# A message-passing layer whose residual is stored into the output early and completed by adding transfers

## The chip, the core and the metric

The kernel runs on one core of a Trainium2 chip. The metric is the device time of one execution in microseconds; lower is better. Several executions are timed and their median stands for the kernel. One more execution is recorded by the hardware profiler, and every row in this document comes from such a record.

The engines go by the profile's names: PE (TensorE, matmul; PEld is its weight load), DVE (VectorE), ACT (ScalarE), POOL (GpSimd) and SP (SyncE, which issues most transfers). A name with q behind it is the engine's own sequencer. Each engine works through a program of its own, in order, and waits on semaphores for the others.

## What is computed

There are 50,000 nodes with 128 numbers each (`x`), and 25,000 edges with 32 numbers each. With `h = relu(layernorm(x))`:

```python
msg_input = concatenate([h[src], h[dst], edge_attr], axis=-1)
m = relu(relu(msg_input @ Wm1 + bm1) @ Wm2 + bm2)
agg = segment_sum(m, dst, num_segments=50000)
u = relu(concatenate([h, agg], axis=-1) @ Wu1 + bu1)
out = x + h + (u @ Wu2 + bu2)
```

All is float32. The edges are sorted by `dst`, and low node numbers have more edges than high ones.

## The kernel before

The program has two parts with a barrier between them.

**The first part** has 49 steps of 512 edges and 1,024 nodes each. SP loads the nodes (`xn`) and the edges, POOL gathers the two ends of each edge with indirect transfers (`xg`, line 258), DVE and ACT normalise, PE transposes and multiplies. Three things leave a step. The messages, already multiplied by the lower half of `Wu1`, stay in SBUF (`msgs`, 196 tiles of 128 edges). The product of h and the upper half of `Wu1`, with its bias (called `hu`), is stored from `ht` into `hu_scratch` in DRAM (line 224). And x + h + `b_out` is computed on DVE in `xh_o` (lines 372 and 378) and stored into `xh_scratch` in DRAM (line 226). The last steps of SP's program load the first four groups of both scratch tensors back (lines 124 and 127).

**The second part** has 98 groups of 512 nodes; the last group overlaps the one before it, so that only its new rows are stored. A group needs the edge tiles that contain its nodes: two at least (the regular ones, `n` = 0 and 1), and further ones between the two (`more`). A table of ranges says which; every engine loads four groups of it at a time into registers (line 617). For each tile:

- DVE makes a one-hot matrix `hot` of 128 edges by 512 nodes (line 657);
- ACT copies the tile's messages into a shorter float format, the high part (`high`, line 705);
- POOL subtracts the high part from the messages, the low part (`low`, line 637);
- PE multiplies low and high part by the one-hot and sums over the tiles in a PSUM bank (lines 744 and 745).

For each group, DVE adds the sum to `hu` (`add_w_h`, line 677; called the sum below, its operand `hu_i`); ACT applies relu (`u_of`, line 724, `u_t`); PE multiplies by `Wu2` (`outs`, line 773); DVE adds the result to the loaded x + h (`finish`, line 688, into `xh_o`); and SP stores it (line 571).

The order is written by hand, as one body per group and engine. In body g, DVE makes the one-hots of g, then the sum of g-2, then the finish of g-4. ACT makes the high parts of g, then `u_t` of g-2. POOL makes the low parts of g. PE makes the outs of g-3, then the sums of g. SP loads `hu` of g+1, loads `xh` of g, and stores the out of g-4. `hu_i`, `xh_i` and the out tiles have four slots each. DVE's and ACT's work on group g waits for PE's sum of g-4.

What matters in these bodies of the second part is who waits for whom. `u_of` waits for DVE's sum of the same group; DVE's sum waits for PE and for the loaded `hu`; the low parts wait for the high parts; DVE's one-hots wait for neither. An engine reaches an instruction only when those ahead of it in its own program have been issued.

Of the kernel before, what the change touches and what calls it, by code (L numbers as in the profile page):

```python
# [14 lines left out]
P = 128  # L15
N, E, D, DE = 50000, 25000, 128, 32
W = 4 * P
# [35 lines left out]
def build(nc, x, ends, dst_rows, dst_cols, edge_t, wm1, bm1, wm2, bm2, wu1, bu1, wu2, bu2, out):  # L53
    with ExitStack() as ctx:
# [11 lines left out]
        xh_d = nc.dram_tensor("xh_scratch", (GROUPS, P, W), F32).ap()  # L66
# [14 lines left out]
        hu_i, xh_i = sb("hu_i", [P, 4, W]), sb("xh_i", [P, 4, W])  # L81
# [26 lines left out]
        s_ldh = [sem(f"hu_loaded{i}") for i in range(4)]  # L108
        s_ldx = [sem(f"xh_loaded{i}") for i in range(4)]
# [3 lines left out]
        s_lo, s_lo_x = sem("low_parts_ready"), sem("more_low_parts_ready")  # L113
# [6 lines left out]
        s_out = [sem(f"out_stored{i}") for i in range(4)]  # L120


        def load_hu(sp, g, slot):
            sp.dma_start(hu_i[:, slot, :], hu_d[g]).then_inc(s_ldh[slot], 16)

        def load_xh(sp, g, slot):
            sp.dma_start(xh_i[:, slot, :], xh_d[g]).then_inc(s_ldx[slot], 16)


        with ExitStack() as one:  # L130
# [38 lines left out]
            def sync_1(sp):  # L169
# [383 lines left out]
        with ExitStack() as two:  # L553
# [4 lines left out]
            out_o = xh_o[:].rearrange("p a b w -> p (a b) w")  # L558
            p_agg, p_out = banks[0:4], banks[4:8]

            def sync_2(sp):
                for half in range(2):
                    sp.wait_ge(s_sto[half], 32 * ((STEPS + 1 - half) // 2))

                def store(g, slot):
                    sp.wait_ge(s_fin, g + 1)
                    if below(g, GROUPS - 1):
                        rows, of = out[bass.ds(g * W, W), :], out_o[:, slot, :]
                    else:
                        rows, of = out[NEW:N, :], out_o[(NEW - LAST) // 4:P, slot, :]  # L570
                    sp.dma_start(rows.rearrange("(p j) d -> p (j d)", j=4), of).then_inc(s_out[slot], 16)
# [11 lines left out]
                run_steps(sp, GROUPS + 4, 4, GROUPS, 4, body)  # L583
                for slot in range(4):
                    sp.wait_ge(s_out[slot], 16 * len(range(slot, GROUPS, 4)))

            class EdgeTiles:
# [23 lines left out]
                def visit(self, g, slot, regular, more):  # L611

                    eng = self.eng
                    if slot == 0:

                        n = 8 if below(g, GROUPS - 3) else 2 * (GROUPS - g)
                        eng.load(self.regs[0:n], ranges[0:1, bass.ds(g * 2, n)])  # L617
                    lo = eng.snap(self.regs[2 * slot], min_val=0, max_val=ET - 2)  # L618
                    hi = eng.snap(self.regs[2 * slot + 1], min_val=2, max_val=ET)
                    regular(lo, 2 * slot, 0)  # L620
                    with eng.If(hi > lo + 2):  # L621
                        more(lo + 2, 8 + slot, None)
                        with eng.If(hi > lo + 3):  # L623
                            with eng.Fori(lo + 3, hi, 4) as k:
                                more(k, 12, 0)
                                more(k + 1, 13, 0)
                                with eng.If(hi > k + 2):
                                    more(k + 2, 14, 1)
                                    more(k + 3, 15, 1)
                    regular(lo + 1, 2 * slot + 1, 1)  # L630

            def gpsimd_2(pool):
                tiles = EdgeTiles(pool, "pool")

                def body(g, slot, use):
# [11 lines left out]
                    tiles.visit(g, slot, regular, more)  # L647

                run_steps(pool, GROUPS, 4, GROUPS, 4, body)

            def vector_2(dve):
                tiles = EdgeTiles(dve, "dve")

                def onehots(g, slot):
# [5 lines left out]
                    def regular(k, at, n):  # L660
                        onehot(k, at).then_inc(s_hot, 1)

# [10 lines left out]
                def add_w_h(g, slot, use):  # L673
# [3 lines left out]
                    dve.tensor_tensor(hu_i[:, slot, :], p_agg[slot][:], hu_i[:, slot, :], ALU.add).then_inc(s_pre_u, 1)  # L677

                def finish(g, slot, use):
                    dve.wait_ge(s_o, g + 1)  # L680
                    dve.wait_ge(s_ldx[slot], 16 * use + 16)
                    if at_least(g, 4):
                        dve.wait_ge(s_out[slot], 16 * use)  # L683
                    elif not at_least(g, 1):

                        for half in range(2):
                            dve.wait_ge(s_sto[half], 32 * ((STEPS + 1 - half) // 2))
                    dve.tensor_tensor(out_o[:, slot, :], p_out[slot][:], xh_i[:, slot, :], ALU.add).then_inc(s_fin, 1)  # L688

                def body(g, slot, use):  # L690
                    if below(g, GROUPS):
                        onehots(g, slot)
                    if at_least(g, 2) and below(g, GROUPS + 2):
                        add_w_h(g - 2, (slot - 2) % 4, use - (slot < 2))
                    if at_least(g, 4):
                        finish(g - 4, slot, use - 1)

                run_steps(dve, GROUPS + 4, 8, GROUPS, 4, body)

            def scalar_2(act):  # L700
# [31 lines left out]
                run_steps(act, GROUPS + 2, 4, GROUPS, 4, body)  # L732

            def tensor_2(pe):
# [5 lines left out]
                def sums(g, slot):  # L740
                    to = p_agg[slot][:]
# [25 lines left out]
                def outs(g, slot):  # L767
                    to = p_out[slot]
# [8 lines left out]
                def body(g, slot, use):  # L777
                    if at_least(g, 3):
                        outs(g - 3, (slot - 3) % 4)
# [3 lines left out]
                run_steps(pe, GROUPS + 3, 8, GROUPS, 4, body)  # L783
# [38 lines left out]
```

## Time and profile before

| | us |
|---|---|
| median of 3 runs | 1094.21 |
| lowest and highest | 1083.83 and 1110.29 |
| profiled execution | 1094.58 |
| its span, first to last instruction | 1092.7 |

Busy time over the span, by the page: PE 762.1 us (70%), DVE 732.4 us (67%), POOL 556.1 us (51%), ACT 522.0 us (48%). The first part ends near 808 us, where all engines load the first ranges. A share over the whole span mixes the two parts, so a stretch inside one of them is the better view. Times in the rows are counted from the span's start. A row of the timeline that ends in x2 is two instructions of one kind in a row; the second number is the time from the start of the first to the end of the last. Neighbouring instructions of one engine overlap a little at their ends, so the distance between two starts is shorter than one duration.

### The profile page before, as it was taken

Reading aid. Unit: us, or ns where it says so; the run is one execution under the profiler, and the core shown is the slowest. Engines: PE = TensorE matmul, PEld = TensorE weight load, DVE = VectorE, ACT = ScalarE, POOL = GpSimd, SP = SyncE. Lnnn points to the kernel's source line nnn. Section 1 sums busy time; section 2 is a strip of 40 time slices with the busy share of each in tenths; the row PEclk is TensorE's granted clock in tenths of the full one; section 3 lists DMA queues with packets and bytes.
Section 4 is the critical chain, followed back from the end, with each engine's and each line's share of the span. In section 5 each row is a group of like instructions: output and inputs, shape, how many; then the busy total and the mean of one; then the engine's idle time right before and its main releaser. Section 6 shows DMA issues by size and latency. Waiting matters only on the chain. (4 is left out here: it accounts for less than half of the span.)

```text
span 1092.7 us, 19199 instructions
## 1 busy us (share of the span) xinstructions
PE 762.1 (70%) x3158; PEld 439.2 (40%) x3159; DVE 732.4 (67%) x2481; ACT 522.0 (48%) x1236; POOL 556.1 (51%) x732
## 2 busy tenths in 40 slices
PE   0655557575555856566676655576779999999998
PEld 0323223332222332323333322233345667677776
DVE  3563556665545666456566655456659999999998
ACT  0444445554344555445455544445655444444553
POOL 7643455444455444445554444554129766555553
PEclk9976878878788988678887887788889999999999
DMA  6242434443434444344444434344430678999999
GB/s 173 66 152 83 148 107 154 151 136 120 132 107 150 149 151 126 112 135 144 133 151 149 143 113 137 109 145 151 164 116 30 196 233 282 304 324 326 356 355 339
DMA packets 99723, 184.53 MB, mean 169 GB/s; under 512 B 15101, under 2 KB 16512, under 8 KB 99700
## 3 DMA queue, kind: packets, MB, share of 16 engines
q1 hardware_dynamic: 87156, 158.57, 42.5%
q0 software_dynamic: 12544, 25.72, 9.7%
q8 instruction: 6, 0.10, 0.0%
q14 instruction: 17, 0.14, 0.0%
HBM read 107.25 MB, written 76.98 MB: 169 GB/s over the span
## 5 line engine op out<-in xcount | busy, mean ns | idle before, releaser
L258 POOL DMA_INDIRECT xg<-x_in,ends_now x392 | 380.2, 970 | 132.0 <-issue 120.6
L637 POOL TENSOR_TENSOR low<-msgs,high 128x128 fp32r<-128x128 f32 x303 | 168.8, 582 | 147.0 <-ACT high L705 146.9
L508 PE MATMUL bank<-ht,w_uh 128*128 128x512 f32 x196 | 126.8, 733 | 104.4 <-ACT ht L453 93.7
L448 ACT ACTIVATE ht<-bank 128x512 f32<-128x512 f32 x196 | 108.1, 594 | 178.4 <-remote 158.8
L657 DVE TENSOR_SCALAR hot<-node,dst_f,minus_base 128x512 fp32r<-128x512 f32 x303 | 165.8, 599 | 12.0 <-issue 10.5
L517 PE MATMUL bank<-ht,w_src 128*128 128x512 f32 x98 | 67.8, 780 | 151.4 <-issue 105.1
L744 PE MATMUL bank<-hot,low 128*128 128x512 f32 x303 | 138.2, 456 | 12.4 <-POOL low L637 11.3
L441 ACT ACTIVATE zn<-xn,shift,rstd 128x128 f32<-128x128 f32 x343 | 141.5, 483 | 5.3 <-DVE shift L364 5.3
L349 DVE RECIPROCAL r<-sd 128x16 f32<-128x16 f32 x49 | 12.3, 252 | 193.0 <-ACT sd L457 176.4
L256 POOL COPY ends_now<-ends_all 128x16 int32 (+2 forms) x23 | 4.6, 198 | 248.0 <-PE bank L501 248.0
L745 PE MATMUL bank<-hot,high 128*128 128x512 f32 x303 | 121.1, 400 | 0.0
L724 ACT ACTIVATE u_t<-hu_i 128x512 f32<-128x512 f32 x98 | 61.9, 632 | 114.7 <-DVE hu_i L677 114.3
L508 PEld LDWEIGHTS bank<-ht,w_uh 128*128 128x128 f32 x196 | 35.9, 219 | 189.3 <-ACT ht L448 103.0
L773 PE MATMUL bank<-w_out,u_t 128*128 128x128 f32 x784 | 106.4, 279 | 3.8 <-ACT u_t L724 2.8
L773 PEld LDWEIGHTS bank<-w_out,u_t 128*128 128x128 f32 x784 | 99.7, 191 | 22.3 <-ACT u_t L724 9.5
L390 DVE TENSOR_SCALAR xg<-xg,mean,rstd 128x128 f32<-128x128 f32 x392 | 105.9, 347 | 0.0
L316 DVE BATCH_NORM_STATS2 bn<-xn 128x6 f32<-128x128 f32 x392 | 98.8, 277 | 0.0
L705 ACT ACTIVATE high<-msgs 128x128 fp32r x303 | 78.9, 301 | 32.2 <-PE bank L745 19.2
L501 PE MATMUL bank<-ident,xg 128*128 128x128 f32 x392 | 60.0, 285 | 47.9 <-remote 36.8
L453 ACT ACTIVATE ht<-bank,b_u 128x512 f32<-128x512 f32 x98 | 68.0, 694 | 41.5 <-PE bank L508 34.6
L744 PEld LDWEIGHTS bank<-hot,low 128*128 128x128 f32 x303 | 57.7, 191 | 64.0 <-issue 48.3
L321 DVE BATCH_NORM_STATS2 bn<-xg 128x6 f32<-128x128 f32 x392 | 80.4, 274 | 4.1 <-issue 4.1
(73 smaller groups left out, 1050.5 us busy)
## 6 DMA issues: line engine op xcount, KB each, us to landing
hu_scratch<-ht SPq DMA_DIRECT2D x49, 512.0 KB, 2.8
xh_scratch<-xh_o SPq DMA_DIRECT2D x49, 512.0 KB, 3.7
hu_i<-hu_scratch SPq DMA_DIRECT2D x98, 256.0 KB, 4.3
xh_i<-xh_scratch SPq DMA_DIRECT2D x98, 256.0 KB, 3.9
out<-xh_o SPq DMA_DIRECT2D x97, 256.0 KB, 3.9
xn<-x_in SPq DMA_DIRECT2D x48, 512.0 KB
xg<-x_in,ends_now POOLq DMA_INDIRECT x392
edge<-edge_t_in SPq DMA_DIRECT2D x49, 64.0 KB
```

The source lines that it names most:

```text
L258: pool.indirect_dma_start(xg[:, slot, t, :], None, x, bass.IndirectOffsetOnAxis(ap=ends_now[:, slot8, t:t + 1], axis=0)).then_inc(s_xg[slo ...
L316: dve.bn_stats(bn[:, slot % 2, 8 + t, :], xn[:, slot, t, :])
L321: ins = dve.bn_stats(bn[:, slot % 2, t, :], xg[:, slot, t, :])
L390: ins = dve.tensor_scalar(to, of, mean[:, slot % 2, t:t + 1], rstd[:, slot % 2, t:t + 1], ALU.subtract, ALU.mult)
L441: ins = act.activation(zn[:, prev % 2, t - 8, :], xn[:, prev, t - 8, :], ACT.Identity, bias=shift[:, prev % 2, t:t + 1], scale=rstd[:, pre ...
L448: act.activation(ht[:, prev % 2, q, :], p_tr[q][:], ACT.Relu).then_inc(s_ht, 1)
L508: pe.matmul(p_hu[:], w_uh[:], ht[:, slot % 2, 2 + n, :], start=True, stop=True).then_inc(s_hus, 1)
L637: return pool.tensor_tensor(low[:, at, :], msgs[:, k, :], high[:, at, :].bitcast(F32), ALU.subtract)
L657: return dve.tensor_scalar(hot[:, at, :], node[:], dst_f[:, bass.ds(k, 1)], minus_base[:, bass.ds(g, 1)], ALU.subtract, ALU.is_equal)
L744: pe.matmul(to, low[:, at, :], hot[:, at, :], start=start, stop=False, skip_group_check=True)
L745: return pe.matmul(to, high[:, at, :], hot[:, at, :], start=False, stop=stop, skip_group_check=True)
L773: ins = pe.matmul(to[:, j * D:(j + 1) * D], u_t[:, slot % 2, j * P:(j + 1) * P], w_out[:], start=True, stop=True)
```

## The change

In the first part, the store of x + h goes to the output itself; `xh_scratch`, `xh_i` and the loads of them are gone. Eight groups of `hu` instead of four are loaded ahead. In the second part the finish moves from DVE to ACT and becomes a plain copy from PSUM into tiles that were `ht` before (eight slots); it comes behind `u_of` in ACT's body. POOL then issues, for two groups at a time, a transfer that adds these tiles to what stands in the output. One of the two regular low parts of each group (`n` = 1) moves from POOL to DVE, behind the second one-hot.

```diff
@@ first part, SP
-                    if not below(s, STEPS - 1) and below(s, STEPS + 1):
+                    if not below(s, STEPS - 1):
                         for g in range(2 * (s - STEPS + 1), 2 * (s - STEPS + 2)):
                             load_hu(sp, g, g)
-                            load_xh(sp, g, g)
...
-                        sp.dma_start(xh_d[to].rearrange("g p f -> p g f"), xh_o[:, half]).then_inc(s_sto[half], 16)
+                        if below(s, STEPS + 2):
+                            sp.dma_start(out[bass.ds((s - 3) * 2 * W, 2 * W), :].rearrange("(h p j) d -> p h (j d)", h=2, p=P),
+                                         xh_o[:, half]).then_inc(s_sto[half], 16)
+                        else:
...
@@ second part, SP
-                    if at_least(g, 3) and below(g, GROUPS - 1):
+                    if at_least(g, 3) and below(g, GROUPS - 5):
                         sp.wait_ge(s_ut, g - 2)
-                        load_hu(sp, g + 1, (slot + 1) % 4)
-                    if below(g, GROUPS) and at_least(g, 4):
-                        sp.wait_ge(s_fin, g - 3)
-                        load_xh(sp, g, slot)
-                    if at_least(g, 4):
-                        store(g - 4, slot)
+                        load_hu(sp, g + 5, (slot + 5) % 8)
@@ second part, POOL
                     def regular(k, at, n):
-                        pool.wait_ge(s_hi, 2 * g + n + 1)
-                        part(k, at).then_inc(s_lo, 1)
+                        if n == 0:
+                            pool.wait_ge(s_hi, 2 * g + 1)
+                            part(k, at).then_inc(s_lo, 1)
...
+                    if below(g, GROUPS):
+                        tiles.visit(g, slot, regular, more)
+                    if slot % 2 == 1 and at_least(g, 5):
+                        add_to_out(g - 5, (slot - 5) % 8)
+
+                def add_to_out(g, slot):
+                    pool.wait_ge(s_fin, g + 2)
+                    if not at_least(g, 1):
+                        wait_for_stores(pool)
+                    if below(g, GROUPS - 2):
+                        pool.dma_start(out[bass.ds(g * W, 2 * W), :].rearrange("(h p j) d -> p h (j d)", h=2, p=P),
+                                       out_o[:, slot:slot + 2, :], accum_op=ALU.add).then_inc(s_out[slot // 2], 16)
+                    else:
...
@@ second part, DVE
                     def regular(k, at, n):
                         onehot(k, at).then_inc(s_hot, 1)
+                        if n == 1:
+                            dve.wait_ge(s_hi, 2 * g + 2)
+                            dve.tensor_tensor(low[:, at, :], msgs[:, k, :], high[:, at, :].bitcast(F32), ALU.subtract
+                                              ).then_inc(s_lo_v, 1)
...
-                    dve.tensor_tensor(out_o[:, slot, :], p_out[slot][:], xh_i[:, slot, :], ALU.add).then_inc(s_fin, 1)
...
-                    if at_least(g, 4):
-                        finish(g - 4, slot, use - 1)
@@ second part, ACT
                     if below(g, GROUPS):
                         high_parts(g, slot)
-                    if at_least(g, 2):
-                        u_of(g - 2, (slot - 2) % 4)
+                    if at_least(g, 2) and below(g, GROUPS + 2):
+                        u_of(g - 2, (slot - 2) % 8)
+                    if at_least(g, 4):
+                        finish(g - 4, (slot - 4) % 8, use - (slot < 4))
+
+                def finish(g, slot, use):
+                    act.wait_ge(s_o, g + 1)
+                    if not at_least(g, 1):
+                        wait_for_stores(act)
+                    if at_least(g, 8):
+                        act.wait_ge(s_out[slot // 2], 16 * use)
+                    act.activation(out_o[:, slot, :], p_out[slot % 4][:], ACT.Copy).then_inc(s_fin, 1)
@@ second part, PE
-                        pe.wait_ge(s_lo, 2 * g + n + 1)
+                        pe.wait_ge(s_lo if n == 0 else s_lo_v, g + 1)
```

`wait_for_stores` waits until all stores of the first part have landed. The bodies of the second part now repeat every 8 groups (ACT: 16) instead of every 4 (DVE and PE: 8).

## Rows read from the trace of the kernel before

**Rows 1.** Windows of the second part: stretch, its length, busy time (instructions) of each engine, granted clock, DMA share, GB/s
```profile
835.00:883.00 48.00, 46.90 (x224) 31.63 (x224) 48.00 (x88) 23.03 (x75) 36.68 (x64) 1.00 0.54 166
883.00:932.00 49.00, 46.02 (x247) 33.24 (x245) 49.00 (x88) 22.60 (x71) 29.72 (x54) 1.00 0.85 270
932.00:1079.00 147.00, 138.49 (x795) 106.41 (x795) 147.00 (x272) 72.87 (x208) 77.60 (x143) 1.00 0.99 339
```

**Rows 2.** Waits from 835 us on: who waited for whom, us in total, times, longest
```profile
ACT u_t L724 <- DVE hu_i L677: 114.3, 90, 3.5
```

**Rows 3.** Timeline of DVE in a group of two tiles: start, us, what
```profile
1057.56 0.67 DVE L677 TENSOR_TENSOR hu_i<-bank,hu_i 128x512 f32<-128x512 f32 x1
1058.16 0.67 DVE L688 TENSOR_TENSOR xh_o<-bank,xh_i 128x512 f32<-128x512 f32 x1
1058.76 0.98 DVE L657 TENSOR_SCALAR hot<-node,dst_f,minus_base 128x512 fp32r<-128x512 f32 x2
1059.67 0.67 DVE L677 TENSOR_TENSOR hu_i<-bank,hu_i 128x512 f32<-128x512 f32 x1
```

**Rows 4.** Timeline of ACT around the same group
```profile
1051.88 0.69 ACT L705 ACTIVATE high<-msgs 128x128 fp32r x3
1054.05 0.63 ACT L724 ACTIVATE u_t<-hu_i 128x512 f32<-128x512 f32 x1 [1.48 <-DVE hu_i L677]
1055.49 0.65 ACT L705 ACTIVATE high<-msgs 128x128 fp32r x2 [0.81 <-PE bank L745]
...
1058.27 0.63 ACT L724 ACTIVATE u_t<-hu_i 128x512 f32<-128x512 f32 x1 [1.08 <-DVE hu_i L677]
1058.81 0.49 ACT L705 ACTIVATE high<-msgs 128x128 fp32r x2
```

**Rows 5.** Timeline of DVE in the first part: two small differences and sums
```profile
408.68 0.20 DVE L332 TENSOR_TENSOR pair<-bn 128x32 f32<-128x32 f32 x1 [2.13 <-issue]
408.79 0.18 DVE L333 TENSOR_TENSOR diff<-bn 128x16 f32<-128x16 f32 x1
```

**Rows 6.** Timeline of ACT in the first part: evictions from PSUM, two and one
```profile
429.59 1.08 ACT L448 ACTIVATE ht<-bank 128x512 f32<-128x512 f32 x2
...
441.94 0.60 ACT L448 ACTIVATE ht<-bank 128x512 f32<-128x512 f32 x1 [4.29 <-remote]
```

**Rows 7.** Timeline of POOL around the group of rows 3
```profile
1055.97 0.88 POOL L637 TENSOR_TENSOR low<-msgs,high 128x128 fp32r<-128x128 f32 x2 [1.82 <-ACT high L705]
...
1059.27 1.21 POOL L637 TENSOR_TENSOR low<-msgs,high 128x128 fp32r<-128x128 f32 x2 [0.90 <-ACT high L705]
```

**Rows 8.** Timeline of DVE and of POOL in a group of five tiles
```profile
849.61 2.78 DVE L657 TENSOR_SCALAR hot<-node,dst_f,minus_base 128x512 fp32r<-128x512 f32 x5
...
850.14 2.99 POOL L637 TENSOR_TENSOR low<-msgs,high 128x128 fp32r<-128x128 f32 x5 [0.92 <-ACT high L705]
```

**Rows 9.** The page, costliest groups: the issues of the gather
```profile
L258 POOL DMA_INDIRECT xg<-x_in,ends_now x392 | 380.2, 970 | 132.0 <-issue 120.6
```

**Rows 10.** The page, DMA queues: packets, MB, share of 16 engines
```profile
q1 hardware_dynamic: 87156, 158.57, 42.5%
q0 software_dynamic: 12544, 25.72, 9.7%
```

**Rows 11.** Windows with the sums alone (line 677): DVE busy (instructions), clock, DMA
```profile
835.00:883.00 48.00, 8.80 (x13) 1.00 0.54 166
883.00:932.00 49.00, 11.37 (x17) 1.00 0.85 270
932.00:1079.00 147.00, 42.68 (x64) 1.00 0.99 339
```

**Rows 12.** Windows with the one-hots alone (line 657)
```profile
835.00:883.00 48.00, 34.89 (x64) 1.00 0.54 166
883.00:932.00 49.00, 30.34 (x54) 1.00 0.85 270
932.00:1079.00 147.00, 75.60 (x144) 1.00 0.99 339
```

More of the change, by code:

```diff
@@ L80, in build @@
         msgs = sb("msgs", [P, ET + SPARE, D])
-        hu_i, xh_i = sb("hu_i", [P, 4, W]), sb("xh_i", [P, 4, W])
+        hu_i = sb("hu_i", [P, 8, W])
         ht = sb("ht", [P, 2, 4, W])
@@ L106, in build @@
         s_sto = [sem(f"scratch_stored{i}") for i in range(2)]
-        s_ldh = [sem(f"hu_loaded{i}") for i in range(4)]
-        s_ldx = [sem(f"xh_loaded{i}") for i in range(4)]
+        s_ldh = [sem(f"hu_loaded{i}") for i in range(8)]
         s_hot, s_hot_x = sem("onehots_ready"), sem("more_onehots_ready")
         s_hi, s_hi_x = sem("high_parts_ready"), sem("more_high_parts_ready")
-        s_lo, s_lo_x = sem("low_parts_ready"), sem("more_low_parts_ready")
+        s_lo, s_lo_v, s_lo_x = sem("low_parts_ready"), sem("last_low_parts_ready"), sem("more_low_parts_ready")
         s_used = [sem(f"further_tiles_used{i}") for i in range(2)]
@@ L119, in build, with wait_for_stores @@
         s_fin = sem("out_ready")
-        s_out = [sem(f"out_stored{i}") for i in range(4)]
+        s_out = [sem(f"pair_added_to_out{i}") for i in range(4)]
+        def wait_for_stores(eng):
+            eng.wait_ge(s_sto[0], 32 * ((STEPS + 1) // 2) + 16)
+            eng.wait_ge(s_sto[1], 32 * (STEPS // 2))
         def load_hu(sp, g, slot):
             sp.dma_start(hu_i[:, slot, :], hu_d[g]).then_inc(s_ldh[slot], 16)
-        def load_xh(sp, g, slot):
-            sp.dma_start(xh_i[:, slot, :], xh_d[g]).then_inc(s_ldx[slot], 16)
         with ExitStack() as one:
@@ L225, in body @@
                         sp.wait_ge(s_xh, 2 * (s - 2))
[L226 removed]
+                        if below(s, STEPS + 2):
+                            sp.dma_start(out[bass.ds((s - 3) * 2 * W, 2 * W), :].rearrange("(h p j) d -> p h (j d)", h=2, p=P),
+                                         xh_o[:, half]).then_inc(s_sto[half], 16)
+                        else:
+                            sp.dma_start(out[NEW - W:NEW, :].rearrange("(p j) d -> p (j d)", j=4), xh_o[:, half, 0]
+                                         ).then_inc(s_sto[half], 16)
+                            sp.dma_start(out[NEW:N, :].rearrange("(p j) d -> p (j d)", j=4),
+                                         xh_o[(NEW - LAST) // 4:P, half, 1]).then_inc(s_sto[half], 16)
                 run_steps(sp, STEPS + 3, 4, STEPS - 2, 4, body)
@@ L557, in build @@
             u_t = sb("u_t", [P, 2, W], on=two)
-            out_o = xh_o[:].rearrange("p a b w -> p (a b) w")
+            out_o = ht[:].rearrange("p a b w -> p (a b) w")
             p_agg, p_out = banks[0:4], banks[4:8]
             def sync_2(sp):
[L562 to L571, printed above, removed]
+                wait_for_stores(sp)
                 def body(g, slot, use):
-                    if at_least(g, 3) and below(g, GROUPS - 1):
+                    if at_least(g, 3) and below(g, GROUPS - 5):
                         sp.wait_ge(s_ut, g - 2)
-                        load_hu(sp, g + 1, (slot + 1) % 4)
-                    if below(g, GROUPS) and at_least(g, 4):
-                        sp.wait_ge(s_fin, g - 3)
-                        load_xh(sp, g, slot)
-                    if at_least(g, 4):
-                        store(g - 4, slot)
-                run_steps(sp, GROUPS + 4, 4, GROUPS, 4, body)
-                for slot in range(4):
-                    sp.wait_ge(s_out[slot], 16 * len(range(slot, GROUPS, 4)))
+                        load_hu(sp, g + 5, (slot + 5) % 8)
+                run_steps(sp, GROUPS, 8, GROUPS - 5, 8, body)
             class EdgeTiles:
@@ L645, in more @@
                         part(k, at).then_inc(s_lo_x, 1)
-                    tiles.visit(g, slot, regular, more)
-                run_steps(pool, GROUPS, 4, GROUPS, 4, body)
+                    if below(g, GROUPS):
[10 more added lines that the diff above has]
+                    else:
+                        pool.dma_start(out[NEW - W:NEW, :].rearrange("(p j) d -> p (j d)", j=4), out_o[:, slot, :],
+                                       accum_op=ALU.add).then_inc(s_out[slot // 2], 16)
+                        pool.dma_start(out[NEW:N, :].rearrange("(p j) d -> p (j d)", j=4),
+                                       out_o[(NEW - LAST) // 4:P, slot + 1, :], accum_op=ALU.add
+                                       ).then_inc(s_out[slot // 2], 16)
+                run_steps(pool, GROUPS + 4, 8, GROUPS, 8, body)
+                for pair in range(4):
+                    count = len(range(pair, GROUPS // 2, 4)) + (1 if (GROUPS // 2 - 1) % 4 == pair else 0)
+                    pool.wait_ge(s_out[pair], 16 * count)
             def vector_2(dve):
@@ L676, in add_w_h @@
                     dve.wait_ge(s_ldh[slot], 16 * use + 16)
[L677 to L681, printed above, removed]
-                    if at_least(g, 4):
[L683 to L687, printed above, removed]
-                    dve.tensor_tensor(out_o[:, slot, :], p_out[slot][:], xh_i[:, slot, :], ALU.add).then_inc(s_fin, 1)
+                    dve.tensor_tensor(hu_i[:, slot, :], p_agg[slot % 4][:], hu_i[:, slot, :], ALU.add).then_inc(s_pre_u, 1)
                 def body(g, slot, use):
```

20 lines of the change are left out of this document (9 added, 11 removed).

## The prediction

> **What bounds the kernel now.** The page's slices show two halves: about 800 us of gathering and messages, then 284 us in which 98 groups of 512 nodes are summed and finished. I read the second half alone, since the first keeps its instructions. The windows come first [rows 1]: from 835 us on, DVE is busy for every microsecond of every stretch, PE for 138.5 of the last 147 us, ACT for half, POOL for half, and the 16 DMA engines reach 0.99. TensorE's granted clock stays at 1.00, its 2.4 GHz level, so the clock plays no part. The waits agree [rows 2]: ACT waits for DVE's sum (`hu_i`) in almost every group, 114.3 us in all. The timeline shows a turn of DVE in a group of two tiles [rows 3]: sum at 1057.56, finish at 1058.16, two one-hots from 1058.76, next sum at 1059.67: 0.60 + 0.60 + 0.91 = 2.11 us.
>
> **What ACT does in that turn** [rows 4]: `u_t` starts 0.71 after the sum starts, the two high parts follow 0.54 later and take 0.49, and then it waits 1.08 us for the next sum. Today this wait costs nothing, because DVE's next sum asks nothing of ACT's high parts of the same turn. The change ends that, and this decides my forecast.
>
> **The change part by part.** *First part.* The 49 stores of x + h go to `out` instead of a scratch tensor, with the same bytes in the same 2 KB rows on the same queue (the last as two issues), and eight `hu` loads stand where four `hu` and four `xh` loads stood. Zero; nothing needs hiding.
>
> *DVE* loses the finish (0.60 a group) and gains one low part. No row has a 128x128 difference on DVE. A 128x32 one lets the next start after 0.11 us [rows 5], a 128x512 one after 0.60 [rows 3]; on the straight line between them 128 columns take 0.11 + 96/480 x 0.49 = 0.21. DVE's own work in a two-tile turn falls to 2.11 - 0.60 + 0.21 = 1.72 us.
>
> *The new wait.* In group g, DVE's low part waits for ACT's second high part of g. ACT's program reaches it only behind `u_t` of g-3 and, new, the finish of g-5; that `u_t` waits for DVE's sum of g-3, which DVE makes just before the one-hots of g. Behind the waiting low part on DVE stands the sum of g-2, for which ACT waits in its turn. So sum, `u_t`, finish, high parts, low part, next sum become one circle, gone round once per group. Its length: sum to `u_t` 0.71, `u_t` to the next ACT instruction 0.54 [rows 4]; the finish from PSUM 0.48 (two such evictions end in 1.08, one lasts 0.60 [rows 6]); two high parts 0.49 [rows 4]; from a high part's end to the instruction that waits for it, its address computed after the wait, 0.17 (first high part 1058.81 plus 0.29, POOL's low part 1059.27 [rows 4, 7]); the low part 0.21. Together 2.60 us.
>
> *The shared memory path.* POOL's first low part starts in the same moments as DVE's. Where POOL's low parts run beside DVE's one-hots, five one-hots take 2.78 us instead of two in 0.98, so 0.60 for each further one against 0.45 [rows 3, 8]: 0.15 of stretch on 512 columns. On 128 columns I take a quarter, 0.04; ends 0 and 0.15. The turn is 2.64 us. Without the address step (0.04 for the hop, not 0.17) and without stretch it is 2.47; with the whole stretch 2.75. A third tile adds one high part, 0.20 [rows 4]; where five or more tiles keep DVE the longer one, the exchange of finish for low part still saves 0.39.
>
> *Register loads.* Every fourth group ACT loads tile ranges ahead of its high parts: `u_t` at 1054.05, high parts at 1055.49, so 1.44 instead of 0.54, and 0.65 instead of 0.49 for the pair [rows 4]. The finish now fills 0.48 of that gap; between 0 and 0.58 is left, and I take 0.3, as the load can be issued while the finish runs.
>
> *POOL* loses 98 low parts, off the path, and gains 50 issues, one for two groups and two for the last pair. In its queue low parts of the next group stand behind each issue, and the issue behind ACT's finish. The nearest row is the gather issue, 0.97 us for 128 rows [rows 9]. For 256 rows I take twice that; ends 0.97 and 3.9 (two reads and one write each instead of one and one, doubled again for doubt). In two turns, 5.28 us, POOL's two low parts take at most 1.21 [rows 7], so 4.07 is free, and PE needs those low parts only for a sum two turns later. Zero; beyond 4.07 us POOL would be next.
>
> *DMA.* SP loses 94 `xh` loads inside the second part and 98 stores. Late in the part 339 GB/s went at 0.99 [rows 1], so about 342 at most: a group's three passes of 262 KB need 2.30 us, one pass 0.77, which is as full as DVE. The new group has a load and an adding store. As one pass it makes 1.53 us; reading both operands, two passes, 2.30; at the gather queue's price per byte (9.7% for 25.72 MB against 42.5% for 158.57 MB, 1.41 times [rows 10]) 2.93. I take two passes: under 2.64, hidden by the circle. At 2.93 the late groups lose another 0.3 each.
>
> *The end.* After the last finish POOL issues two transfers, about 1.9 us at the gather's price [rows 9], where SP issued one store, and the landing is an adding one. I take +2.5, ends 0 and +4.
>
> **The sum**, by stretches with their groups (one sum each) [rows 11] and one-hots [rows 12]:
> - 932 to 1079: 64 groups with 144 one-hots, so 16 third tiles: 64 x 2.64 + 16 x 0.20 = 172 against 147: +25.
> - 883 to 932: 17 groups, 54 one-hots: 17 x 2.64 + 20 x 0.20 = 49 against 49: 0.
> - 835 to 883: 13 groups bound by DVE itself: 13 x -0.39 = -5.
> - register loads in 16 of the late groups: +5. The end: +2.5.
>
> That is +27.5 on the profiled execution's own 1094.58 us (span 1092.7), which stands at the median of 1094.21: **1122 us**. With the low ends (turn 2.47, no loads, no end) the sum is +14 - 3 - 5 = +6, 1101; with the high ends (2.75, loads 0.58) +32 + 2 - 3 + 9 + 4 = +44, 1139.
>
> **Rivals.**
>
> *POOL's low part holds DVE's back whole.* Its low part starts 0.17 after the first high part and lasts about 0.46 (two in 0.88 [rows 7]); DVE's could start 0.20 later and would wait 0.26: turn 2.86, +39 + 4 - 2 + 5 + 2.5 = +48, **1143**. Against it: in [rows 8] both sides are stretched, neither is held for all of the other. The Trainium skill, "SBUF — State Buffer", section "Who interferes with whom", states the rule behind this: a DVE instruction with two SBUF inputs contends with a GpSimd one that reads SBUF, and the second to issue blocks. The stretch of [rows 8] bears out the contention, not a full block. Chance 0.12.
>
> *The new transfers bind.* If an adding store costs four passes, a group needs 5 x 0.77 = 3.85 us: 64 x 3.85 - 147 = +99, and 17 x 3.85 - 49 = +16: about **1210**. It decides from 2.4 passes on (2.64 / 0.77 less the load). An issue on POOL of 7 us would give a turn of about 4.1, more still. For it: the queue is full today; against: nothing shows an adding row as slower than its bytes. Chance 0.15.
>
> *Faster: the circle does not close*, because the high parts are ready when DVE gets to its low part. That needs it to be shorter than DVE's 1.72 us, 0.9 less than I add up. Then DVE and the transfers share the bound, about 1.9 us a turn: 64 x 1.9 + 16 x 0.5 - 147 = -17, 883 to 932 at 1.9 + 0.5 a third tile -7, the first groups -5, end +2.5: -27, **1068**. For it: DVE is the only engine that is full, and loses a net 0.39 us a group. Against: the order of both programs fixes the circle. Chance 0.08.
>
> *It trades evenly*: the finish and the high parts lie closer together than these rows, and the loss late equals the gain early, time near 1094. Chance 0.05.
>
> **Chances and range.** My forecast has 0.60, of which 0.20 lies under +2% (1116); 2% either way is about what a measurement of this kernel can tell from no change. Faster by over 2%: 0.08. Within: 0.20 + 0.05 = 0.25. Slower: 0.40 + 0.12 + 0.15 = 0.67. The range goes from my low end 1101 up through the block to a light case of binding transfers, 1160; outside are the faster case, the even one and most of the transfers' case.
>
> **What would show it.** In the late stretch DVE no longer full, idle before the low part with ACT's high part as releaser, about 0.9 us per group; sums 2.6 to 2.8 us apart where 2.11 stood; ACT busy for about two thirds and no longer waiting 1.08 us for the sum; DVE's low part near 0.3 us long (0.45 if POOL blocks it); POOL's issues under 4 us; the DMA share under 0.95. Sums nearer than 2.3 us would break the circle; a DMA share at 1.0 or DVE waiting on sums would put the bound in the transfers or POOL.

## The result: slower, by 47 to 57 us where 27.5 were forecast

The changed kernel takes **1150.03 us** (median, 1144.46 to 1156.08), the kernel before beside it 1102.56 us (1083.83 to 1110.29): 47 us by the medians. The ratio compares fast runs alone, four of the ten of the kernel before (1083.83 to 1100.05), and is 1.0509, interval 1.0451 to 1.0567, which makes 56 us. The spans of the two profiled executions, 1092.7 and 1149.6 us, lie 56.9 apart. The direction held and the time lies inside the range of 1101 to 1160, but the difference is about twice the forecast one.

I read the two traces against each other by the starts of VectorE's (DVE's) sums, one for each of 98 groups, and cut them where the prediction's stretches end [rows 11]: 13 turns early, 17 in the middle, 63 late, 4 last; ahead of them the start (from the first load of tile ranges to the first sum), behind them the end (from the last sum to the end of the span). All in us, worked out from the profiled executions:

| kernel | start | early 13 | middle 17 | late 63 | last 4 | end | second part |
|---|---|---|---|---|---|---|---|
| before | 26.9 | 50.7 | 47.8 | 145.4 | 7.2 | 6.0 | 284.1 |
| after | 26.0 | 53.6 | 49.8 | 175.9 | 7.5 | 15.8 | 328.5 |
| difference | -0.9 | +2.9 | +2.0 | +30.5 | +0.3 | +9.8 | +44.4 |
| predicted | 0 | -5 | 0 | +25 and +5 | 0 | +2.5 | +27.5 |

So the second part holds 44.4 us. The late stretch came out as forecast; the early one and the end did not. The other 12.5 us between the two spans lie in the first part (808.6 us before, 821.1 after), which the prediction put at zero and which is taken up in the last experiments.

The windows of the changed kernel (columns as in [rows 1]) show the late bound gone from where it was:

```profile
835.00:883.00 48.00, 43.81 (x191) 27.83 (x191) 47.06 (x86) 24.21 (x80) 32.10 (x57) 1.00 0.34 72
883.00:932.00 49.00, 44.13 (x235) 33.79 (x235) 44.21 (x87) 28.95 (x85) 30.22 (x47) 1.00 0.80 163
981.00:1030.00 49.00, 39.31 (x224) 30.79 (x224) 37.05 (x76) 27.96 (x75) 22.28 (x32) 1.00 0.90 186
```

In place of the 1.00 of [rows 1], DVE is busy for 37.05 of 49 us, in which 18 sums start: 12 us idle, 0.66 a group. TensorE has 39.31, ScalarE (ACT) 27.96, GpSimd (POOL) 22.28, the DMA engines 0.90. Nothing is full, and the clock stays at its 2.4 GHz level: a closed chain sets the pace. The waits from 835 us to the last sum name its links (who waits for whom, us in total, times, longest):

```profile
ACT u_t L727 <- DVE hu_i L693: 118.3, 95, 4.1
POOL out L649 <- ACT ht L743: 106.7, 45, 2.9
PEld bank L757 <- POOL low L627: 55.9, 42, 2.2
DVE low L676 <- ACT high L708: 31.8, 60, 0.8
```

ACT waits for the sum as it did in [rows 2], 1.25 us each time; new is the fourth line, DVE waiting for ACT's high part. The second and third are the ones the prediction made little of: POOL stands 2.4 us before each issue, until ACT's finish is done, and TensorE then waits for POOL's low parts.

The timeline shows three places, in picked lines: two early groups, two late turns, and the end.

```profile
870.24 0.93 ACT L708 ACTIVATE high<-msgs 128x128 fp32r x4
870.65 1.20 POOL L649 DMA_DIRECT2D out<-ht  x1 [2.55 <-ACT ht L743]
871.67 1.90 POOL L627 TENSOR_TENSOR low<-msgs,high 128x128 fp32r<-128x128 f32 x4
871.77 1.96 DVE L676 TENSOR_TENSOR low<-msgs,high 128x128 fp32r<-128x128 f32 x1
873.66 0.67 DVE L693 TENSOR_TENSOR hu_i<-bank,hu_i 128x512 f32<-128x512 f32 x1
...
880.48 2.11 POOL L627 TENSOR_TENSOR low<-msgs,high 128x128 fp32r<-128x128 f32 x4
...
881.29 3.87 DVE L669 TENSOR_SCALAR hot<-node,dst_f,minus_base 128x512 fp32r<-128x512 f32 x5
...
1054.78 0.68 DVE L693 TENSOR_TENSOR hu_i<-bank,hu_i 128x512 f32<-128x512 f32 x1
1055.50 0.63 ACT L727 ACTIVATE u_t<-hu_i 128x512 f32<-128x512 f32 x1 [1.22 <-DVE hu_i L693]
1056.03 0.58 ACT L743 ACTIVATE ht<-bank 128x512 f32<-128x512 f32 x1
1056.51 0.50 ACT L708 ACTIVATE high<-msgs 128x128 fp32r x2
1057.15 0.29 DVE L676 TENSOR_TENSOR low<-msgs,high 128x128 fp32r<-128x128 f32 x1 [0.78 <-ACT high L708]
1057.27 1.20 POOL L649 DMA_DIRECT2D out<-ht  x1 [2.55 <-ACT ht L743]
1057.36 0.68 DVE L693 TENSOR_TENSOR hu_i<-bank,hu_i 128x512 f32<-128x512 f32 x1
...
1059.09 0.50 ACT L708 ACTIVATE high<-msgs 128x128 fp32r x2
...
1059.56 0.46 POOL L627 TENSOR_TENSOR low<-msgs,high 128x128 fp32r<-128x128 f32 x1 [0.51 <-ACT high L708]
...
1059.73 0.44 DVE L676 TENSOR_TENSOR low<-msgs,high 128x128 fp32r<-128x128 f32 x1 [0.38 <-ACT high L708]
...
1060.09 0.68 DVE L693 TENSOR_TENSOR hu_i<-bank,hu_i 128x512 f32<-128x512 f32 x1
...
1133.80 0.69 DVE L693 TENSOR_TENSOR hu_i<-bank,hu_i 128x512 f32<-128x512 f32 x1 [0.64 <-PE bank L758]
...
1136.69 0.60 ACT L743 ACTIVATE ht<-bank 128x512 f32<-128x512 f32 x1 [0.34 <-PE bank L786]
1137.59 0.91 POOL L652 DMA_DIRECT2D out<-ht  x1 [0.24 <-ACT ht L743]
1138.16 1.24 POOL L654 DMA_DIRECT2D out<-ht  x1
```

**Late.** From the sum at 1054.78 to the next at 1057.36 every start follows from the one before: 0.72 to `u_t`, 0.53 to the finish, 0.48 to the high parts, 0.50 for the two, 0.14 to DVE's low part, 0.21 to the sum: 2.58 us, the circle of the prediction. In that turn POOL waits for the finish and starts its issue, and makes no low part. In the next, to 1060.09, its low part runs beside DVE's, which takes 0.44 instead of 0.29: 2.73.

**Early.** POOL waits for the finish, issues for 1.20 us, and then makes the four low parts that piled up in one go. DVE's low part, issued 0.10 later, lasts 1.96 us, the length of the whole burst, and the sum comes after it. This is the only one of the 98 low parts that is held so long. In two more of the early turns one one-hot is held behind such a burst instead, for 1.58 us (among the five from 881.29) and 1.61, and in a fourth turn DVE waits 0.80 us for TensorE, which has waited 1.05 for a low part of POOL's. These four turns of five tiles last 4.68 to 5.14 us, the other six 3.46 to 3.97.

**End.** The last finish is done at 1137.3, 3.5 us after the last sum. The issues last until 1139.4, and the last transfer lands 8.0 us after its issue began:

```profile
out<-ht POOLq DMA_DIRECT2D x1, 168.0 KB, 8.0
```

That is the issue of the last rows (kilobytes, us to landing). Behind the landing at 1146.2 POOL's closing drain (the sequencer's DRAIN instruction) runs from 1146.31 to 1149.32, 0.2 us before the end of the span.

### The profile page after: what moved, and what is told of

Same layout as the page of the kernel before. It is cut to its first block and busy times, and to the rows that moved or that the text cites. A ratio compares the mean times of both kernels' runs of the same rounds, so it can differ in the third digit from the quotient of the medians.

```text
span 1149.6 us, 18616 instructions
## 1 busy us (share of the span) xinstructions
PE 770.3 (67%) x3158; PEld 454.0 (39%) x3159; DVE 712.3 (62%) x2481; ACT 567.2 (49%) x1334; POOL 559.7 (49%) x684
## 5 line engine op out<-in xcount | busy, mean ns | idle before, releaser
L513 PE MATMUL bank<-ht,w_uh 128*128 128x512 f32 x196 | 132.1, 762 | 97.4 <-ACT ht L458 88.3
L669 DVE TENSOR_SCALAR hot<-node,dst_f,minus_base 128x512 fp32r<-128x512 f32 x303 | 169.0, 610 | 32.9 <-issue 28.1
L627 POOL TENSOR_TENSOR low<-msgs,high 128x128 fp32r<-128x128 f32 x205 | 126.3, 696 | 75.3 <-ACT high L708 73.6
L649 POOL DMA_DIRECT2D out<-ht x48 | 58.1, 1211 | 112.3 <-ACT ht L743 109.8
L786 PEld LDWEIGHTS bank<-w_out,u_t 128*128 128x128 f32 x784 | 103.8, 194 | 10.0 <-ACT u_t L727 1.1
```

Source lines behind the costliest of these rows:

```text
L513: pe.matmul(p_hu[:], w_uh[:], ht[:, slot % 2, 2 + n, :], start=True, stop=True).then_inc(s_hus, 1)
L627: return pool.tensor_tensor(low[:, at, :], msgs[:, k, :], high[:, at, :].bitcast(F32), ALU.subtract)
L669: return dve.tensor_scalar(hot[:, at, :], node[:], dst_f[:, bass.ds(k, 1)], minus_base[:, bass.ds(g, 1)], ALU.subtract, ALU.is_equal)
L786: ins = pe.matmul(to[:, j * D:(j + 1) * D], u_t[:, slot % 2, j * P:(j + 1) * P], w_out[:], start=True, stop=True)
```

## Experiments

Theory: the late turn is the circle of the prediction, and what was missed is POOL's issue: its bursts early, its transfers at the end. Rivals: the adding itself, the low part's place on DVE whatever ACT does ahead of it, or the first part.

**ACT finishes first.** The finish of g-5 is put ahead of `u_t` of g-3 in ACT's program, so it fills ACT's wait for the sum and leaves the circle.

```
+                    if at_least(g, 4):
+                        finish(g - 4, (slot - 4) % 8, use - (slot < 4))
                     if at_least(g, 2) and below(g, GROUPS + 2):
                         u_of(g - 2, (slot - 2) % 8)
-                    if at_least(g, 4):
-                        finish(g - 4, (slot - 4) % 8, use - (slot < 4))
```

> The changed kernel, with ACT's finish of g-4 put ahead of u_t of g-2 in its body, so that it lies outside the circle (sum, u_t, high parts, low part, next sum) and in ACT's 1.08 us of waiting. The circle theory: the late turn of 2.57 to 2.74 us loses the finish's 0.48 and comes to 2.1 to 2.3, some 82 groups x 0.48 = 39 us less, about 1110. If the adding transfers or POOL's issues set the turn, nothing changes: 1145 to 1155.

Measured: 1115.59 us, ratio 1.0181 (1.01 to 1.0263). The late stretch falls from 175.9 to 155.3 us, 0.33 a turn. An exchange of two instructions on an engine that is busy 57% of the time takes back 31 us of the second part (297.8 against 328.5), 20.6 of them late: the circle is what set the late pace. The gain is short of the 39 us expected. Two-tile turns without a register load average 2.34 us, above the expected 2.1 to 2.3, as DVE's low part now starts while one of POOL's runs in 97 of the 98 groups (51 in the changed kernel), and lasts 0.44 us by the median (0.29 there).

```profile
1027.64 0.63 ACT L727 ACTIVATE u_t<-hu_i 128x512 f32<-128x512 f32 x1 [0.87 <-DVE hu_i L693]
1028.17 0.49 ACT L708 ACTIVATE high<-msgs 128x128 fp32r x2
1028.57 0.58 ACT L743 ACTIVATE ht<-bank 128x512 f32<-128x512 f32 x1
```

The lines are ACT's timeline in that kernel: the finish stands behind the high parts, which start 0.53 us after `u_t` (1027.64 to 1028.17) where the changed kernel has 1.01 (1055.50 to 1056.51). The end, 13.8 us, stays long.

**POOL takes the low part back.** The second tile's low part returns to POOL; the finish stays on ACT behind `u_t`, the adding transfers stay.

```
-                        if n == 0:
-                            pool.wait_ge(s_hi, 2 * g + 1)
+                        pool.wait_ge(s_hi, 2 * g + n + 1)
                         part(k, at).then_inc(...)
```

> The changed kernel, with the second low part back on POOL. The circle theory: DVE then waits for nothing that ACT makes in the same turn, its own work is 1.51 us, and the turn falls to what the transfers (about 2.1) or PE allow: about 1105 (1095 to 1115). If the adding transfers set the turn: 1145 to 1155. If POOL's issues ahead of its low parts set it, POOL has more to do now: slower than 1150.

Measured: 1098.33 us, ratio 0.9999 (0.995 to 1.0049). Late 133.6 us, below the 145.4 of the kernel before: with DVE's wait for ACT gone and the finish off DVE. The late and middle turns gain 11.8 and 2.7, the early turns and the end lose 2.2 and 9.6: the gain of the finish's move pays for POOL's adding transfers, and no more.

**Both.** ACT finishes first, and POOL makes both low parts: the two edits above together.

> Both edits: the finish ahead of u_t, and the second low part on POOL. The circle theory: each edit alone opens the same circle, so both together give no more than the better of the two, about 1100 to 1110. If they were two separate costs their gains would add, about 1065 to 1075.

Measured: 1080.9 us, ratio 0.9869 (0.9827 to 0.9911), and in a later series 0.9896 (0.9857 to 0.9935); the second part of that series' profile is 264.2 us against 284.1 before. This lies between the two forecasts. The exchange on ACT still gains 16.7 us beside the other edit (280.9 to 264.2), where it gained 30.7 alone: the two gains overlap in part, and I had expected them to overlap in full. The waits from 835 us to the last sum point to a reason, first those of the kernel with the low part back on POOL, then those with both:

```profile
POOL out L648 <- ACT ht L738: 32.2, 26, 3.2
```

```profile
POOL out L648 <- ACT ht L738: 1.9, 3, 0.8
```

With POOL making both low parts, its wait for a late finish stands ahead of them; an early finish takes that wait away.

**Plain stores by POOL.** `accum_op` is dropped; the outs overwrite x + h.

> The changed kernel, with POOL's transfers storing instead of adding, so that the outs overwrite x + h in the output. The circle theory: the turns stay at 2.57 to 2.74, the DMA share of the late stretch falls from 0.9 to about 0.6, and only the end gets shorter: 1138 to 1150. If the adding itself sets the turn: towards 1105.

Measured: 1132.51 us, ratio 1.0327 (1.0252 to 1.0402). Late turns hardly move (172.9 against 175.9), the end comes down from 15.8 to 12.1, the early turns from 53.6 to 51.7. The DMA share from 981 to 1030 us is 0.59 where it was 0.90. The issue's price falls as well; the first line is from the page of the changed kernel, the second from this one's:

```profile
L649 POOL DMA_DIRECT2D out<-ht x48 | 58.1, 1211 | 112.3 <-ACT ht L743 109.8
```

```profile
L649 POOL DMA_DIRECT2D out<-ht x48 | 35.0, 730 | 112.6 <-ACT ht L742 112.6
```

An adding issue takes 1.21 us, a plain one of the same 256 rows 0.73. Adding costs 9 us of the second part, 3.0 of them late, which is 0.05 a turn: it does not set the late turn.

**Stores by SyncE.** The same plain stores, behind the same waits, issued by SyncE.

```
-                    if slot % 2 == 1 and at_least(g, 5):      (POOL's loop)
+                    if slot % 2 == 1 and at_least(g, 5):      (SP's loop, behind load_hu)
                         add_to_out(g - 5, (slot - 5) % 8)
```

> The changed kernel with the outs written by plain stores that SyncE issues at the same places and behind the same waits; GpSimd issues no transfer in the second part, and x + h is overwritten instead of added to. Theory (GpSimd's issue of 1.2 us, behind its wait for the finish, holds back its low parts in the early groups and its transfers lengthen the end, but the late turn is the circle): groups of five tiles come down from 4.06 to about 3.6 us a turn (11 of them, -5 us); the end behind the last sum comes down from 15.8 to about 7 us (-9); the two-tile turns stay at 2.7 us (51 of them, +28 over the kernel before). Sum: some 28 to 30 us over the kernel before, ratio 1.025 to 1.03. Rival (the issue costs nothing, only the adding did): as the kernel with plain stores by GpSimd, ratio 1.033, end 12 us. Rival (GpSimd's issue also sets the late turn): two-tile turns fall to 2.5 us and the ratio to under 1.02.

Measured: 1134.6 us, ratio 1.0318 (1.022 to 1.0416). In the profile each of the theory's numbers holds: five-tile turns 3.63 us on average against 4.06, the end 7.2 against 15.8, two-tile turns 2.76 against 2.74. The second part is 30.0 us over that of the kernel before, at the upper end of the forecast 28 to 30; the ratio is a little over it and does not separate this kernel from the one with plain stores by POOL, but the turns do. The five-tile group on DVE, with no issue on POOL:

```profile
858.97 2.61 DVE L668 TENSOR_SCALAR hot<-node,dst_f,minus_base 128x512 fp32r<-128x512 f32 x5
861.50 0.54 DVE L675 TENSOR_TENSOR low<-msgs,high 128x128 fp32r<-128x128 f32 x1
```

The low part is held for 0.54 us; the longest of all 98 in this kernel is 0.58, where the changed one has 1.96.

**The low part alone.** The kernel before, with only the second tile's low part moved to DVE.

```
+                        if n == 1:
+                            dve.wait_ge(s_hi, 2 * g + 2)
+                            dve.tensor_tensor(low[:, at, :], ...).then_inc(s_lo_v, 1)
```

> The kernel before with one edit: the second tile's low part of each group on VectorE, as in the changed kernel; the finish stays on VectorE and the stores stay plain. Theory (the long turn of 2.74 us is a closed circle of sum, ACT's u_t, finish, two high parts and the low part): without the finish in it the circle is 2.1 us, and VectorE's own work binds instead, one-hots 0.53 x 2, low part 0.3 to 0.45, sum 0.6 and finish 0.6, so 2.45 to 2.6 us a two-tile turn against 2.19 in the kernel before: 51 x 0.27 to 0.42 and about as much on 31 three-tile turns, +20 to +30 us, ratio 1.02 to 1.03, end unchanged at 6 us. Rival (putting the low part on VectorE behind ACT's high part is what costs, whatever stands ahead of it on ACT): turns of 2.74 us or more and a ratio of 1.035 or over. Rival (the low part hides in VectorE's idle time): turns of 2.2 us, ratio 1.0.

Measured: 1147.4 us, ratio 1.0404 (1.0302 to 1.0505), a second part of 330.5 us where the whole change has 328.5: more than expected. The ratio is the one that the first rival gave (1.035 or over), but the turn is neither rival's: 2.63 us with two tiles, 3.29 with three. DVE's timeline there, and a window of the late turns:

```profile
1047.59 0.68 DVE L683 TENSOR_TENSOR hu_i<-bank,hu_i 128x512 f32<-128x512 f32 x1
1048.19 0.67 DVE L694 TENSOR_TENSOR xh_o<-bank,xh_i 128x512 f32<-128x512 f32 x1
1048.79 1.25 DVE L659 TENSOR_SCALAR hot<-node,dst_f,minus_base 128x512 fp32r<-128x512 f32 x2
1049.97 0.28 DVE L666 TENSOR_TENSOR low<-msgs,high 128x128 fp32r<-128x128 f32 x1
1050.17 0.68 DVE L683 TENSOR_TENSOR hu_i<-bank,hu_i 128x512 f32<-128x512 f32 x1
```

```profile
932.00:1079.00 147.00, 125.55 (x650) 83.76 (x649) 140.54 (x274) 59.14 (x171) 40.90 (x71) 1.00 0.86 270
```

No line shows a wait: 0.60 + 0.60 + 1.18 + 0.20 = 2.58 us of DVE's own work, and DVE is busy for 140.54 of 147 us. The circle without the finish, by the steps of the changed kernel's trace 2.58 - 0.48 = 2.10 us, is shorter and lies under it; DVE waits 4.5 us in all for ACT's high parts here, 31.8 in the changed kernel. The mechanism of the theory holds; its size was short, as the two one-hots take 1.25 here and 0.98 in [rows 3]. The low part on DVE costs about the same in two arrangements for two reasons: here DVE is full, in the change it waits for ACT.

**A later issue.** On the kernel with both edits, POOL issues each pair one group later.

```
-                    if slot % 2 == 1 and at_least(g, 5):
-                        add_to_out(g - 5, (slot - 5) % 8)
+                    if slot % 2 == 0 and at_least(g, 6):
+                        add_to_out(g - 6, (slot - 6) % 8)
```

> The kernel with both mends (ACT finishes ahead of u_t; GpSimd takes the second low part back), and GpSimd's issue of a pair moved one group later, so that the finish that it waits for is a whole group old. Theory (GpSimd's wait for the finish and the issue behind it make bursts of low parts that hold VectorE's one-hots for 1.5 to 2 us in the early groups): five-tile turns from 3.64 to 3.4 us, three-tile turns from 2.5 to 2.4, two-tile turns at 1.88; 3 to 6 us under the kernel with both mends, ratio to the kernel before 0.98 to 0.985. Rival (the issue itself, not its wait, makes the bursts): the same as the kernel with both mends, 0.987.

Measured: 1093.94 us, ratio 0.9934 (0.9887 to 0.9982), second part 271.6 us: 7 us more than without the delay, and five-tile turns of 3.85 us instead of 3.67. A miss: the wait was down to 1.9 us in all already, so little was left to gain from it. I take it that what remains of the bursts comes from the issue itself, as a low part that comes due while it lasts is late wherever the issue stands; the next experiment bears on that. Why this kernel loses 7 us is not shown.

**Half as many issues.** On the kernel with both edits, one adding transfer for four groups, but for the last six.

```
+                    if slot % 4 == 3 and at_least(g, 7) and below(g, 96):
+                        add_to_out(g - 7, (slot - 7) % 8, 4)
```

> The kernel with both mends (ACT finishes ahead of u_t; GpSimd takes the second low part back), and GpSimd issues one adding transfer for four groups instead of two, but for the last six groups: half as many issues. Theory (the issue itself keeps GpSimd from its low parts, which then come in a burst and hold VectorE; issuing earlier or later does not help, fewer issues do): if one issue of four groups takes 1.8 us (0.91 for one group and 1.2 for two in the trace), 23 issues take 42 us where 46 took 55; five-tile turns from 3.64 to about 3.5, 2 to 5 us under the kernel with both mends, ratio to the kernel before 0.98 to 0.985. Rival (what counts is GpSimd's total work, and a longer issue makes longer bursts): no gain, 0.987 or a little over.

> The kernel with both mends once more, beside the one with issues of four groups on the same chip: ratio 0.983 to 0.991 to the kernel before, as in its first runs.

Measured on one chip: 1093.49 us, ratio **0.9821** (0.9781 to 0.986), and the kernel with both edits 1101.56 us, 0.9896 (0.9857 to 0.9935). The issues cost less than expected: the 25 on this line, 23 of them for four groups, average 1.31 us. Five-tile turns are 3.45 us against 3.67, the second part 260.5 against 264.2. This is the fastest version, 1.8% under the kernel before. What it runs into next shows in a late window, with the DMA engines' share the last column but one:

```profile
932.00:980.00 48.00, 48.00 (x299) 41.75 (x298) 47.58 (x82) 37.93 (x104) 36.53 (x64) 1.00 1.08 241
```

In this stretch DVE, TensorE and the transfers are all full.

**The first part.** The kernel before with x + h kept in the output's rows, and the kernel before unchanged.

```
-                        sp.dma_start(xh_d[to].rearrange("g p f -> p g f"), xh_o[:, half])...
+                        sp.dma_start(out[bass.ds((s - 3) * 2 * W, 2 * W), :].rearrange(...), xh_o[:, half])...
-            sp.dma_start(xh_i[:, slot, :], xh_d[g])...
+            sp.dma_start(xh_i[:, slot, :], out[bass.ds(g * W, W), :].rearrange(...))...
```

> The kernel before with x + h kept in the output's rows instead of a scratch tensor: the first part stores it there, as in the changed kernel, and the second part loads it from there. The prediction put the first part's edit at zero, and the second parts of the kernels so far explain 3 to 6 us less than their ratios show. Theory (zero, the first part only scatters from run to run): ratio 0.995 to 1.005. Rival (the stores into the output cost the first part something): ratio 1.005 to 1.01, that is 5 to 10 us, and a first part over 812 us.

> The kernel before, unchanged, as a measure of the scatter: ratio 0.996 to 1.004; its first part in the profile between 805 and 820 us if that part scatters by itself, where both profiles of this first part so far had 809 and 815.

Measured: 1.0031 (1.0003 to 1.006) and 1.0018 (0.9988 to 1.0047), which do not differ clearly from each other; the stores into the output cost 0.6% at most, 7 us. The unchanged kernel's first part was 808.6 us in the profile shown and 827.4 in this one, where the one through the output had 826.5. So the first part of one and the same program scatters between profiles by more than the 12.5 us by which the changed kernel's profile differs there. The whole edit of the first part, with its eight loads of `hu`, can be set beside the unchanged one within one series: 815.2 us in the kernel with SyncE's stores, 814.9 in the one with the low part alone. The edit costs nothing that these runs can tell; why the changed kernel's own profile is 12.5 us longer there stays open. The forecast of 805 to 820 us for the unchanged one was too narrow.

## Why the prediction fell short

Two steps failed, both on POOL's issue: it was put at zero while the groups run, as hidden in POOL's free time, and at +2.5 us at the end, by its issue alone. The circle held.

**The circle: right in mechanism and size.** It was forecast at 2.60 us without stretch and read as 2.58 in the trace. The late stretch cost 30.5 us, where +25 and +5 for register loads were summed. Inside, two errors cancel. The stretch is 0.15 us in the turns in which POOL's low part runs beside DVE's (27 of 38 late two-tile turns without a load, 2.74 us on average) and 0 in those where POOL issues (11, 2.57), where I took 0.04 throughout. A third tile costs less than the 0.20 taken: ten such turns average 2.78, against 2.69 with two. Register loads cost 2.96 against 2.69 in 10 turns of two tiles and 3.27 against 2.78 in 5 of three, 0.34 on average, where 0.3 was taken.

**The end: the term that failed most.** +9.8 for +2.5. I priced the issue and left the landing at "an adding one". It was the landing that grew: four adding transfers are under way together, the last lands 8.0 us after its issue began, at 1146.2, and POOL's drain of 3.0 us follows. With plain stores from POOL the last lands after 2.9 us, and the drain lasts 4.2. SyncE's plain stores give 7.2 us in all, so 8.6 of the 9.8 belong to POOL's adding transfers. Plain ones from POOL give 12.1: 3.7 are the adding, 4.9 the issuing from POOL with its drain.

**The early groups: +2.9 for -5.** The step "bound by DVE itself" failed, and with it the zero for POOL. DVE loses the finish, but POOL's issue, which I hid in POOL's free time, is not hidden in groups of five and more tiles: there [rows 8] show POOL's low parts at 2.99 us beside DVE's 2.78, so an issue of 1.2 us for two groups has no cover there. Its low parts come late and in a burst, and hold DVE or the sums. With SyncE's plain stores, without issue and adding, the same 13 turns take 48.7 us: 4.9 of the 7.9 belong to POOL's adding issues. The rest is the difference between -2.0 and the forecast -5. The low part lasts 0.50 us there on average, where 0.21 from start to start was taken, and the first two of the 13 turns of the kernel before hold no finish that could be saved.

**The middle**: +2.0 for 0. The sum counted register loads in the late groups alone. The five middle turns with a load take 15.9 us where they took 12.8 before, +3.0; the other twelve take 1.0 less. The misses, 7.3 + 7.9 + 2.0, make the 17 us between 44.4 and 27.5; the first part's 12.5 come on top in the profiled spans.

**The rivals.** *POOL holds DVE back whole* had its mechanism right and its price wrong; that its 1143 lies nearest to the time is luck. In the trace, of 51 of DVE's low parts that start while one of POOL's is running, 43 end 0.13 to 0.17 us after the end of a POOL low part. In 30 of these it is the last of POOL's row, and one is the 1.96 us one, behind four. In the other 21 DVE's is done, after 0.55 us at most, while POOL's row goes on. So DVE is held to the end of a POOL instruction, and only the last 0.15 of its own 0.29 is left to do; I had priced the hold by start to start, 0.26, and in every turn. The Trainium skill's "SBUF — State Buffer", section "Who interferes with whom", says that the second to issue blocks. The trace agrees in these 43 overlaps. A single one costs 0.15 us here, the one burst that holds to its end 1.7. I read [rows 8] as against a full hold, and there one-hots are stretched, not a low part with two inputs in SBUF. *The new transfers bind* did not come: the share is 0.90. But it was near. From the page's queue of POOL's transfers (packets, MB, share of 16 engines),

```profile
q0 software_dynamic: 25856, 51.32, 24.0%
```

less the gather's 9.7% of a 1092.7 us span [rows 10], the 25.6 MB of added rows cost, by estimate, 24.0% x 1149.6 x 16 - 9.7% x 1092.7 x 16 = 2718 us of engine time, 106 a MB. A MB on the hardware queue before took 42.5% x 1092.7 x 16 / 158.57 = 46.9 [rows 10]. So an adding store makes 2.3 passes, where I took 2 and put the point of decision at 2.4. *The circle does not close* is what the kernel with both edits makes of it: its 63 late turns take 125.7 us, 2.00 each, in the later series.

**What would show it.** Sums 2.6 to 2.8 apart, issues under 4 us and a DMA share under 0.95 held. DVE's idle time was 0.66 a group instead of 0.9, ACT's share 57% instead of two thirds. One sign was wrong: ACT still waits for the sum, 1.25 us each time where 1.08 was to go. In the prediction's own circle ACT must wait, from the end of its high parts over DVE's low part and sum to the next `u_t`: 0.14 + 0.21 + 0.72 = 1.07 us in the first late turn. The low part at 0.44 us was named as the sign of a full hold, and it was one.

## What to carry to other kernels

Moving work to an idle engine is priced by the order of that engine's program: trace every new wait back to what produces it, and if the chain returns to its start, the chain's length is the new turn, however idle all its engines are. When a circle is found, ask which of its instructions can stand elsewhere in its engine's queue: here one exchange was worth 31 us. Cost an issue on a compute engine in the busiest groups, not the average ones, and cost the last transfer by its landing and what follows it, not by its issue.

## What was not expected of the hardware

- An adding transfer of 256 rows of 2 KB takes GpSimd 1.21 us to issue, a plain one 0.73; a lone adding one of 128 rows 0.91, and issues that are mostly of 512 rows average 1.31, so most of the price is there once per issue.
- DVE's loads of tile ranges last a median of 1277 ns in the changed kernel and 598 where SyncE stores (name, count, ns least/median/most). POOL's issues alone do not explain it: the median is 600 with them in the kernel whose ACT finishes first, and 1130 without any in the one with the low part alone. What does is not shown:

```profile
L607 DVEq TENSOR_LOAD <-ranges x25: 595/1277/1773, 821.2 to 1126.3; - x25
```

```profile
L596 DVEq TENSOR_LOAD <-ranges x25: 350/598/1048, 815.4 to 1115.3; - x25
```

- One-hots, which read a single 512-column tile, are held by POOL's bursts as well: in the kernel with the low part back on POOL the longest lasts 3234 ns, where the median is 672, and eight of the nine over 1 us end 0.29 us after a POOL low part. Which part of the instruction makes them contend was not tried.
